# A graph network on one core: where the row ends of the softmax maximum travel, when fifteen weight preparations run, and which engine does three additions

### Which function is being tuned?

```python
q, k, v = split(h @ Wqkv + bqkv)                  # h: layer norm of the nodes
a  = einsum('ehd,ehd->eh', q[src] * D**-0.5, k[dst]) + dist_attn + path_attn
mx = segment_max(a, dst)                          # per target node and head
e  = exp(a - mx[dst]);  s = segment_sum(e, dst)
agg = segment_sum(v[src] * (e / s[dst]), dst)
h1 = node_feature + agg @ Wo + bo
h2 = gelu(layer_norm(h1) @ W1 + b1) @ W2 + b2
return h1 + h2                                    # and x = x + this
```

### What does the change do?

- The row ends no longer go through DRAM. TensorE turns the five columns of `ends` into five rows on one partition (1 x 112), VectorE copies them out of PSUM, runs the ladder on 112 numbers in a row instead of 8 rows of 14, and TensorE turns the two rows of carries back into columns. SP's four small DMAs and their waits go.
- `ASKING` is 14: preparations 11 to 14 stand ahead of the softmax's transposes. The last stands behind them in pieces: two of its four column blocks, the transposes of the ends, the third block, the transposes of the carries, the fourth block.
- The hot tables are made in seven pieces of 12 tiles (`MADE`): the first after the subtraction of the maximum, the others inside the message loop, each after message 2 of its turn of 12. `widen` waits for the piece of its turn.
- ScalarE loads the table of Exp before it waits for the subtraction. Ahead of `widen` it waits only for the four stores from the buffer that `widen` writes, not for all nine.
- GpSimd's three additions are gone. VectorE adds the biases of Wo and W2 to `hn` and `xs` between the pair copies and v, and adds `hn` to `xs` in five pieces in `add_wo`. GpSimd's gathers run on without a break.
- SP waits for the two bias rows before it loads Wo.

```diff
-ASKING = 10
+ASKING = 14
+MADE = 12
@@ SP @@
+            sp.wait_ge(s_wo, 32)
             sp.dma_start(wo, ...)
...
-                sp.wait_ge(s_ends, 1)
-                sp.dma_start(ends_d, ends[:, :]).then_inc(s_ends_out, 16)
-                sp.wait_ge(s_ends_out, 16)
-                sp.dma_start(endh[:, :, :], ends_d.rearrange("(t h) v -> h t v", h=H)).then_inc(s_ends_in, 16)
-                sp.wait_ge(s_ends, 2)
-                sp.dma_start(carry_d.rearrange("(t h) v -> h t v", h=H), carh[:, :, :]).then_inc(s_ends_out, 16)
-                sp.wait_ge(s_ends_out, 32)
-                sp.dma_start(carry[:, :], carry_d).then_inc(s_ends_in, 16)
@@ GpSimd @@
-            gather_v(range(RING))
-            pool.wait_ge(s_norm, seen(1))
-            pool.wait_ge(s_wo, 3 * 16)
-            pool.tensor_tensor(hn[:, :, :], hn[:, :, :], rows[:, 0, :]...to_broadcast([P, NC, D]), ALU.add)
-            gather_v(range(RING, NT))
+            gather_v(range(NT))
             pool.wait_ge(s_norm, seen(2))
-            step(pool.tensor_tensor(xs[:, :, :], xs[:, :, :], hn[:, :, :], ALU.add))
-            pool.tensor_tensor(xs[:, :, :], xs[:, :, :], rows[:, 1, :]...to_broadcast([P, NC, D]), ALU.add)
@@ ScalarE @@
+            act.activation(warm[:, :], ones[:, 0:1], ACT.Exp)
             act.wait_ge(s_shift, 1)
...
                 with act.Fori(0, NB4 // 3) as i:
+                    act.wait_ge(s_hot, i + 1)
...
-            wait_early_out()
+            act.wait_ge(s_early_out[1], 16 * 4)
             widen()
@@ VectorE @@
             step(dve.memset(hot[:, NT:NT + 4, :], 0.0))
+            dve.wait_ge(s_wo, 32)
+            dve.wait_ge(s_norm, seen(1))
+            for j, nodes in enumerate((hn, xs)):
+                dve.tensor_tensor(nodes[:, :, :], nodes[:, :, :], rows[:, j, :]...to_broadcast([P, NC, D]), ALU.add)
...
-            dve.wait_ge(s_rel_out, 16)
-            make_hots(pieces[0])
-            dve.wait_ge(s_ends_in, 16)
+            step(dve.memset(carh[:, :, :], -BIG))
+            dve.wait_ge(s_endT, 1)
+            step(dve.tensor_copy(endh..., ps[0:1, 3072:3072 + 5 * 128]...))
...
+            dve.tensor_scalar(by_tile(carh[:, 0, :])..., by_head(run_f)..., -BIG, None, ALU.max)
+            dve.tensor_scalar(by_tile(carh[:, 1, :])..., by_head(run_b)..., -BIG, None, ALU.max).then_inc(s_ends, 1)
+            dve.wait_ge(s_carT, 1)
+            step(dve.tensor_copy(carry[:, :], ps[0:112, 3584:3586]))
             scans(carry[:, 0:1], carry[:, 1:2])
...
             dve.tensor_tensor(lga..., lg..., top..., ALU.subtract).then_inc(s_shift, 1)
+            dve.wait_ge(s_rel_out, 16)
+            make_hots(0)
...
                 dve.tensor_tensor(msg[:, j, :]..., ring[t % RING]..., lg[:, t, :]..., ALU.mult).then_inc(s_msg[j], 1)
+                if t % MADE == 2 and t // MADE + 1 < NT // MADE:
+                    make_hots(t // MADE + 1)
...
                 moments(2, m, hn)
+                dve.tensor_tensor(xs[:, m, :], xs[:, m, :], hn[:, m, :], ALU.add).then_inc(s_added, 1)
@@ TensorE @@
             pe.wait_ge(s_ak, 2)
-            prepare(range(ASKING, len(EARLY)))
+            pe.wait_ge(s_early_in[EARLY_IN[-1]], 16 * EARLY_IN.count(EARLY_IN[-1]))
+            prepare_last((0, 1))
+            pe.wait_ge(s_ends, 1)
+            for v in range(5):
+                last = pe.transpose(ps[0:1, 3072 + 128 * v:3072 + 128 * v + TH], ends[:, v:v + 1], ident[0:TH, 0:TH])
+            last.then_inc(s_endT, 1)
+            prepare_last((2,))
+            pe.wait_ge(s_ends, 2)
+            for v in range(2):
+                last = pe.transpose(ps[0:TH, 3584 + v:3585 + v], carh[:, v, :], ident[0:1, 0:1])
+            last.then_inc(s_carT, 1)
+            prepare_last((3,)).then_inc(s_early_job, 1)
             pe.wait_ge(s_soft, 2)
```

More of the change, by code:

```diff
@@ L403, in build @@
         s_ends = sem("s_ends")
-        s_ends_out = sem("s_ends_out")
-        s_ends_in = sem("s_ends_in")
+        s_endT = sem("s_endT")
+        s_carT = sem("s_carT")
         s_maxT = sem("s_maxT")
@@ L1321, in _ @@
             step(dve.memset(hot[:, NT:NT + 4, :], 0.0))
+            dve.wait_ge(s_wo, 32)
+            dve.wait_ge(s_norm, seen(1))
+            for j, nodes in enumerate((hn, xs)):
+                dve.tensor_tensor(nodes[:, :, :], nodes[:, :, :], rows[:, j, :].unsqueeze(1).to_broadcast([P, NC, D]), ALU.add).then_inc(s_added, 1)
             dve.wait_ge(s_wqkv, 32)
@@ L1356, in combine_run, with make_hots @@
                 dve.nop().then_inc(s_rel, 1)
-            def make_hots(at):
-                dve.tensor_tensor(hot[:, at, :], iota[:, 0:P].unsqueeze(1).to_broadcast([P, PIECE, P]),
-                                  rel[:, at].unsqueeze(2).to_broadcast([P, PIECE, P]), ALU.is_equal).then_inc(s_hot, 1)
+            def make_hots(i):
+                at = slice(MADE * i, MADE * (i + 1))
+                dve.tensor_tensor(hot[:, at, :], iota[:, 0:P].unsqueeze(1).to_broadcast([P, MADE, P]),
+                                  rel[:, at].unsqueeze(2).to_broadcast([P, MADE, P]), ALU.is_equal).then_inc(s_hot, 1)
             dve.wait_ge(s_attb, 32)
@@ L1387, in _ @@
             dve.tensor_reduce(ends[:, 4:5], pen[:, 0:768], AX.X, ALU.min).then_inc(s_ends, 1)
-            dve.wait_ge(s_rel_out, 16)
-            make_hots(pieces[0])
-            dve.wait_ge(s_ends_in, 16)
             seam, hop, run_f, run_b = (chd[:, j, :] for j in range(4))
-            step(dve.memset(chd[:, :, :], 0.0))
+            last_f, first_b, key_in, key_out, cut = (endh[:, j, :] for j in range(5))
             step(dve.memset(carh[:, :, :], -BIG))
-            step(dve.tensor_tensor(seam[:, 1:TT], endh[:, 1:TT, 2], endh[:, 0:TT - 1, 3], ALU.not_equal))
@@ L1405, in _ @@
[L1405 to L1410 removed]
+            dve.wait_ge(s_endT, 1)
+            step(dve.tensor_copy(endh.rearrange("p v (h t) -> p v h t", t=TT),
+                                 ps[0:1, 3072:3072 + 5 * 128].rearrange("p (v q) -> p v q", q=128)[:, :, 0:TH].rearrange("p v (t h) -> p v h t", h=H)))
@@ new lines, in _ @@
+            step(dve.tensor_tensor(seam[:, 1:TH], key_in[:, 1:TH], key_out[:, 0:TH - 1], ALU.not_equal))
+            step(dve.tensor_scalar(seam[:, 1:TH], seam[:, 1:TH], -BIG, None, ALU.mult))
+            step(dve.memset(seam.rearrange("p (h t) -> p h t", t=TT)[:, :, 0:1], -BIG))
+            step(dve.tensor_tensor(hop, seam, cut, ALU.add))
+            step(dve.tensor_tensor_scan(run_f, hop, last_f, -BIG, ALU.add, ALU.max))
+            step(dve.tensor_tensor(run_f[:, 0:TH - 1], run_f[:, 0:TH - 1], seam[:, 1:TH], ALU.add))
@@ new lines, in _, with by_tile, by_head @@
+            step(dve.tensor_tensor(cut[:, 0:TH - 1], cut[:, 0:TH - 1], seam[:, 1:TH], ALU.add))
+            step(dve.tensor_tensor_scan(run_b[:, ::-1], cut[:, ::-1], first_b[:, ::-1], -BIG, ALU.add, ALU.max))
+            step(dve.tensor_tensor(run_b[:, 1:TH], run_b[:, 1:TH], seam[:, 1:TH], ALU.add))
+            def by_tile(row):
+                return row.rearrange("p (t h) -> p h t", h=H)
+            def by_head(row):
+                return row.rearrange("p (h t) -> p h t", t=TT)
+            dve.tensor_scalar(by_tile(carh[:, 0, :])[:, :, 1:TT], by_head(run_f)[:, :, 0:TT - 1], -BIG, None, ALU.max)
@@ L1795, in sort_look, with prepare_last @@
                 last.then_inc(s_looked, 1)
+            def prepare_last(columns):
+                kind, l = EARLY[-1]
+                w, to = early_in[EARLY_IN[-1]], early_banks(len(EARLY) - 1)
+                for k in columns:
+                    for o in range(K4):
+                        last = pe.matmul(to[:, k], w[:, o, k * P:(k + 1) * P], early_s[:, o, :], start=o == 0, stop=o == K4 - 1)
+                return last
             def prepare(parts):
```

33 lines of the change are left out of this document (9 added, 24 removed).

### Where does the old version spend its time?

The page is one execution under the profiler, slowest core; times in us unless marked ns, Lnnn a source line. Parts: engine busy times, 40 slices in busy tenths (PEclk is TensorE's granted clock), DMA queues, the critical chain, the costliest instruction groups (busy, mean ns, idle before and its releaser), DMA issues.

```text
span 1394.4 us, 15192 instructions
## 1 busy us (share of the span) xinstructions
PE 1173.3 (84%) x5432; PEld 822.4 (59%) x5433; DVE 870.1 (62%) x1392; ACT 436.0 (31%) x617; POOL 442.2 (32%) x408
## 2 busy tenths in 40 slices
PE   4597678058798759999997999799799998989996
PEld 4464344033353347744464999567588786778885
DVE  7618326883475557979368997646769877583211
ACT  2315122011211532110053996634232324333220
POOL 5777577783477030111007772000000000010000
PEclk8798889578899979999978999999899999899898
DMA  6216899873766013452016110204645656323001
GB/s 216 45 13 211 278 380 360 277 217 128 242 181 185 17 40 112 136 170 87 31 57 157 49 47 15 91 31 165 206 132 195 206 175 206 108 72 109 0 0 37
DMA packets 74832, 187.83 MB, mean 135 GB/s; under 512 B 14918, under 2 KB 17963, under 8 KB 69524
## 3 DMA queue, kind: packets, MB, share of 16 engines
q1 hardware_dynamic: 45540, 100.35, 21.2%
q0 software_dynamic: 21600, 64.66, 16.1%
q10 hardware_dynamic: 7632, 22.02, 4.2%
HBM read 149.93 MB, written 36.97 MB: 134 GB/s over the span
## 4 chain that ended last, share of the span: by engine, by line
PE 57%; DVE 17%; DMA 10%; issue 6%; ACT 5%; POOL 2%; SPq 2%; DVEq 0%; ACTq 0%; PEldq 0%
PE ps L2138 22%; DMA work<-in_L_gnn_basis 5%; PE ps L2043 5%; PE ps L2101 4%; PE ps L2033 4%; PE ps L1954 4%; DVE aux L1675 3%; PE ps L1810 3%; PE ps L1868 2%; DVE work L1352 2%; PE ps L2013 2%; POOL aux L758 2%; PE ps L1841 2%; PE ps L2086 1%; DMA xs<-in_x 1%
## 5 line engine op out<-in xcount | busy, mean ns | idle before, releaser
L2138 PE MATMUL ps<-work_r,hT_r 128*128 128x512 f32 x600 | 194.8, 406 | 2.1 <-DVE att_r L1647 1.4
L2138 PEld LDWEIGHTS ps<-work_r,hT_r 128*128 128x128 f32 x600 | 114.2, 193 | 32.8 <-issue 4.7
L2138 PE MATMUL ps<-work_r,att_r 128*128 128x512 f32 x300 | 120.8, 403 | 0.0
L736 POOL DMA_INDIRECT etab_d<-aux,edge x80 | 95.2, 1190 | 49.7 <-issue 48.6
L1651 DVE TENSOR_TENSOR bT_r<-bT,fT_r 128x512 fp32r<-128x512 f32 x50 | 38.7, 774 | 107.3 <-ACT fT_r L1080 107.3
L1675 DVE SCALAR_TENSOR_TENSOR aux<-aux,attb 128x1024 f32<-128x1024 f32 x84 | 103.1, 1278 | 2.2 <-DMA aux<-in_L_gnn_basis 2.2
L1810 PE MATMUL ps<-wA 128*128 128x512 f32 x192 | 89.0, 624 | 13.4 <-DMA wA<-in_L_gnn_W_bwd 6.6
L749 POOL DMA_INDIRECT lg<-pair_d,reli x84 | 87.2, 1038 | 29.1 <-issue 25.3
L2138 PE MATMUL ps<-fT_r,wA_r 128*128 128x512 f32 x250 | 87.1, 417 | 10.6 <-DVE bT_r L1651 10.6
L1954 PE MATMUL ps<-work,hT_r 128*128 128x512 f32 x168 | 86.2, 646 | 10.0 <-DVE work L1426 5.7
L1352 DVE SCALAR_TENSOR_TENSOR work<-work,attb 128x1024 f32<-128x1024 f32 x58 | 72.0, 1299 | 28.5 <-DMA work<-in_L_gnn_basis 28.5
(11 more groups left out here) (387 smaller groups left out, 2646.0 us busy)
## 6 DMA issues: line engine op xcount, KB each, us to landing
aux<-in_L_gnn_basis SPq DMA_DIRECT2D x44, 512.0 KB, 3.9
work<-in_L_gnn_basis SPq DMA_DIRECT2D x30, 512.0 KB, 7.6
fT<-in_L_gnn_basis POOLq DMA_DIRECT2D x24, 512.0 KB, 4.4
wA<-in_L_gnn_basis SPq DMA_DIRECT2D x22, 512.0 KB, 3.9
work<-early_d POOLq DMA_DIRECT2D x9, 1024.0 KB, 6.5
wA<-in_L_gnn_W_self ACTq DMA_DIRECT2D x7, 1024.0 KB, 14.9
pair_d<-aux SPq DMA_DIRECT2D x5, 1280.0 KB, 13.7
early_d<-work ACTq DMA_DIRECT2D x5, 1024.0 KB, 17.0
```

The costliest lines, as they stand in the source:

```text
L736: pool.indirect_dma_start(out=etab_d, out_offset=bass.IndirectOffsetOnAxis(ap=row[:, t:t + 1], axis=0), in_=etab[:, t, :], in_offset=None) ...
L2138: last = pe.matmul(o, lhsT, rhs, start=start and n == 0, stop=stop and n == 2)
```

### How long did it take before?

| | |
|---|---|
| median of 3 runs | 1398.02 us (1396.14 to 1404.21) |
| the profiled execution | 1396.14 us, of it 1394.4 from the first to the last instruction (span) |
| TensorE busy | 1173.3 us, 84% of the span |
| VectorE busy | 870.1 us, 62% |
| ScalarE busy | 436.0 us, 31% |
| GpSimd busy | 442.2 us, 32% |
| DMA | 187.83 MB, mean 135 GB/s |
| TensorE's granted clock | 0.918 of full speed on average |

### Did it help?

New time over old: 0.9729, so faster.

The changed kernel takes **1358.81 us** (median of 4 runs, 1357.90 to 1360.03). The kernel before took 1397.08 us beside it (4 runs, 1388.08 to 1404.21). The ratio is 0.9729, with a 95% interval of 0.9687 to 0.9772: 38 us faster. The forecast was 1353.5, with a range of 1341 to 1366.

The account below looks back on a forecast made before the run. It saw TensorE's order of work bounding keys to first message, and GpSimd's gathers the message loop. +5 - 43 + 3 - 8 = -43 took the profiled 1396.1 us to 1353, stated as 1353.5; range 1341 to 1366.

Parts of the forecast that it names:

- The combination ends over 8 us late: A stated sign of being wrong: VectorE's combination of the bases ending more than 8 us later than before.
- Moved preparations: Before the softmax: preparations 11 to 14 fit TensorE's 48.6 us gap, ending near 281, at no cost there.
- The combination, "5 us late": Bases before the softmax: moved megabyte transfers cost 1.6 us each, three wholly and a fourth partly; +5, bounds 0 and 8.
- Rival 1: At the combination: DMA takes the moved megabytes in its spare time, first term 0, total 1348 us; chance 0.2.
- Keys to the first message, 22.6: From keys copied to first message: 22.6 us instead of 65.6, so -43.0; bounds 20.5 and 26.
- The loop, +3: Message loop: 2.6 us gained at its start, 6 lost to gathers held by hot tables; +3, bounds -3 and +7.
- Rival 2: Message loop: hot tables do not hold GpSimd, so +3 becomes -3, total 1347 us; chance 0.1.
- Behind the loop, -8: After the last gather: without GpSimd's additions VectorE's subtractions run freely and the FFN starts earlier; -8, bounds -5 and -11.
- Early additions, 0: Before v: two additions on VectorE, 6.2 us in all, fit idle time; any hold on GpSimd's scatters is absorbed; 0.
- rival 3: GpSimd bounds both ends: scatters held 6.2 us unabsorbed, each table costs its full length; 1361 us, chance 0.17.
- Rival 4: Before the softmax: the asking transposes queue behind preparation 14, making the kernel slower, 1405 us; chance 0.03.
- rival 5: A later stage gives back part, as loads of bases meet busy queues; half lost, 1375 us, chance 0.05.

Follow-up runs that it names:

- order_only: The kernel before with only ASKING changed from 10 to 14, so four preparations stand ahead of the keys' transposes; 1377.67 us, ratio 0.9849.
- ring_of_six: The changed kernel with six buffers instead of three for the bases, each asked for six ahead of its use; 1346.91 us, ratio 0.9611.
- stores_late: The changed kernel with the stores of preparations 11 and 13 asked for only behind ScalarE's copies of the keys; 1350.91 us, ratio 0.9679.
- six_late: The changed kernel with six base buffers and the stores of preparations 11 and 13 asked for behind the keys' copies; 1345.04 us, ratio 0.9596.
- half_messages: six_late with each message made in two instructions of half the heads; 1341.23 us, ratio 0.9605.
- tables_twice: The changed kernel with each hot table inside the message loop made twice; 1358.39 us, ratio 0.9706.
- adds_gpsimd: The changed kernel with the three additions put back on GpSimd; 1367.69 us, ratio 0.9788.
- last_whole: The changed kernel with the last preparation in one piece ahead of the transposes of the row ends; 1365.39 us, ratio 0.9754.
- ends_dram: The changed kernel with the row ends and carries sent through DRAM as before; 1363.31 us, ratio 0.9739.

### Why was the prediction right, and where it was off?

The time fell within the range, and most of the mechanism was as told. That the sum came within some 5 us is in part luck: the combination was 11 us dearer than forecast, and the loop, 5 us cheaper than forecast, gave nearly half of that back. "The combination ends over 8 us late" was among my own signs of being wrong, and it came.

**Moved preparations: right.** TensorE made all four in the gap, and the last half preparation starts right behind the keys. order_only shows that this alone takes 29 us out of the stretch from keys to message.

**The combination, "5 us late": wrong, beyond its upper bound of 8.** The term that was mis-sized is the 1.6 us lost for each megabyte. It measured 3.0 to 3.3, and all four counted, not some three. The 1.6 is the wait of one window shared out over six transfers, a mean and no price at the margin; nor are they six, since ScalarE's queue in the kernel before shows eight asked for from 220.68 to 242.74, which would have made it 1.2. The queues' own time, 1.05 MB at 385 GB/s = 2.7 us, is nearer. The lower bound of 0 rested on the spare bandwidth of the earlier trace rows; the runs show that three buffers don't use it. Rival 1, that DMA takes the megabytes in its spare time, is refuted for this kernel. ring_of_six doesn't revive it, since there the bases come first.

**Keys to the first message, 22.6: right to 2 us.** The ladder took 3.04 us (3.4 forecast), the copy 0.73 (0.7), the scans 1.82 and 1.79. The ends came back 10.3 us after the keys instead of 8.1, because the half preparation ran at the lower clock; with the full clock the stretch is 22.2 to 22.3 (stores_late, six_late, half_messages).

**The loop, +3: wrong in sign by 5 us, within its bounds.** The mis-sized step is "five fall behind that gather: 5.2 to 8.3, I take 6". Of the six tables in the loop of the changed kernel only three hold a gather by 1.0 to 1.1 us (1.97 at 337.56, 2.05 at 351.13, 1.96 at 401.84). Into the other three a gather comes late, with some 0.5 us of the table left, and takes 1.36 to 1.37, what a message costs it too; and messages that would hold gathers by 0.4 are missing meanwhile. Over its 63 gathers the loop loses 12.5 us to stretching (all above 0.95 each) where the kernel before loses 10.7: some 2 us, not 6. tables_twice measures 0.3 net for each further table. The gain of 2.6 that I named is there: the fifth gather after the first message starts 7.2 us behind that message (342.34) instead of 9.25 (369.28), though a table has held one of the four before it for 1.0. So neither of the forecast's signs came, six gathers held by tables and a last gather 95 to 97 us after the first message. Rival 2 (the tables hold nothing) gave nearly the right loop from a wrong reason.

**Behind the loop, -8: right** (-8.8; adds_gpsimd gives back 11). VectorE's four subtractions take some 0.68 us each. **Early additions, 0: nearly.** They held two scatters, 3.9 us in all, of which the idle time took 2:

```profile
145.18 1.18 POOL L727 DMA_INDIRECT etab_d<-aux,edge  x1 [0.30 <-issue]
146.66 3.81 POOL L727 DMA_INDIRECT etab_d<-aux,edge  x1 [0.30 <-issue]
150.78 2.43 POOL L727 DMA_INDIRECT etab_d<-aux,edge  x1 [0.30 <-issue]
...
161.72 1.20 POOL L727 DMA_INDIRECT etab_d<-aux,edge  x1 [5.52 <-issue]
```

The chain is 2.2 us late at 161.72 (159.53 before), which the late combination hides. The number of rival 3, 1361, is close, its mechanism is not the one: GpSimd wasn't the bound ahead of the softmax in the changed kernel, where the last logit gather is issued by 283.3 and the scaling starts at 305.02; it becomes so in ring_of_six. Rival 4's queueing behind preparation 14 doesn't happen here (it ends at 287.9), and nothing is given back behind the FFN (-0.6), so rival 5 falls too.

What stays open: why the clock came back later in the changed kernel than in the kernel before. The length of the pause ahead doesn't sort the cases: after 16.93 us order_only makes the whole preparation in 14.00 us, after 14.70 last_whole needs 16.75.

### What carries over to other kernels?

Before work is moved into an engine's gap, price its transfers at the margin: bytes over the rate at full load (2.7 us here, 3.0 to 3.3 measured), not the mean wait per transfer. If a stream beside it runs through a shallow ring, deepen the ring first, so that the stream is asked for ahead of the moved transfers: it was worth 12 us here, a third of the whole change. And a short operation sent to a queue gained nothing here until what stood ahead of it was cut as well (last_whole against ends_dram).

### What the chip showed that I had not expected

- **A gather is held by what is left of the VectorE instruction that runs when it begins**, and not by one that begins later: 0.4 us by messages of 0.69, 0.4 to 1.4 by tables of 1.75, 0.05 to 0.25 by half messages of 0.42. In the changed kernel from 180 to 450 us, 154 of 162 gathers fit what is left, less 0.1, to 0.15 us; of the other eight, six begin within 0.1 us of an instruction's start. It is the same for tensor_tensor and scalar_tensor_tensor. A VectorE copy out of PSUM holds nothing: the scatter at 145.18 (1.18 us, above) runs under such a copy, which lasts from 143.85 to 146.30. The Trainium skill (SBUF — State Buffer, "Who interferes with whom") says that a VectorE instruction with two SBUF inputs contends with GpSimd instructions that read SBUF, and that the order of issue decides which of the two is blocked. The gathers fit that in one direction only: a gather behind a message waits, but the message of 348.26, behind a gather, takes its usual 0.69. Whether it is the reading of their indices that is held was not tried.
- The same section of the Trainium skill infers that descriptor writing is spared by a tensor_tensor. The rows here speak against that for indirect DMAs: 3.81 us instead of 1.19 for a scatter beside one.
- **The lower clock can last through 5 us of unbroken matmuls** (311 to 316 in the changed kernel, granted clock 0.50), where in stores_late it was gone in the first full window, 302 to 307. It cost some 2 us of the stretch to the first message in one case and nothing in the other.
- **The end of a stage bound by DMA differs from execution to execution** by up to 7 us in five kernels that are the same up to there, while the stretches behind it agree within 1 to 2 us. Small differences of such a stage need many runs, not one profile.
